# Image 0's layer-1 planes made inside layer 0's last group, two of its tiles ahead of the last mix, and input loads and seams of image 0 issued at other places

## The chip, the cores and the metric

The kernel is one launch on one core of a Trainium2 chip. The metric is device time in microseconds, the median of several runs. The program is written engine by engine: TensorE (PE; its weight loads are listed as PEld), VectorE (DVE), ScalarE (ACT), GpSimd (POOL) and SyncE (SP), which issues nearly all DMAs. Each engine runs its own list in order, and semaphores tie the lists together.

## The reference

Four residual layers act on x of shape (4, 32, 128, 128), float32. What they compute, cut to the part that the change touches (`_gn` is a group norm with 16 groups of two channels):

```python
# layer 0
x = x + instance_norm(einsum('oc,bchw->bohw', w1, |gabor(_gn(x))|) + b1)
#   gabor: each of 4*32 planes convolved with 24 complex 15x15 filters, magnitude of each, H and W swapped
# layer 1
x = x + conv5x5(_gn(x), weight)      # 32 -> 32 channels, reflect padding (written with FFTs)
# layer 2
x = x + depthwise3x3(_gn(x), kernels made by a small MLP from the image's channel means)
# layer 3
x = x + dht(truncate16(dht(_gn(x)) * weights))
```

## The kernel before, in words

**Layout.** The four images lie in SBUF as `X`, 128 partitions (32 channels by 4 phases of the pixel grid) by 4 x 4096 float32. Matmuls read float16 pairs: a value is a high part plus a low part, and three products (high-high, high-low, low-high) replace one float32 product.

**Layer 0** is a loop over 16 groups (`NG`, four quarters of each image) of 16 bodies (`CQ`, two channels each), 256 bodies in all. A body convolves patches that SP loads from planes in DRAM (`patches`), ScalarE squares the sums, VectorE adds them (`powers`), ScalarE takes roots, VectorE splits the magnitudes into high and low parts (`split`), and TensorE multiplies them with `w1` into the two banks `py` (`mix`). The mix of body t is issued behind the convolution of body t+1. Each VectorE body also copies the next weights `w1x` (line 1109, one instruction per body, a good clock for the loop); GpSimd's side work is released by that counter, `w1x_ready`. At the end of a group ScalarE copies `py` into `X` (`group_out`), and early in the next group VectorE clears `py` (line 1126) and takes statistics.

**Image 0's first two groups** run while its own planes and the other images' input are still on their way. SP's list (lines 521 to 547) puts behind the patches of body n: half planes and the first part of each seam for n = 9 to 14; `later_input`, twelve loads of 512 KB that bring images 1 to 3 into `X`, for n = 16 to 27; six `seam` writes at n = 20, 23, 26, 28, 29, 30; the layer-1 weights `lw` at n = 24. SP issues the patches of body n about two bodies ahead. VectorE takes the statistics of image b in group 1, two pieces a body, and waits for that image's four loads first (`xt_in[b - 1]`, before bodies 18, 22 and 26). The patches of group 2 wait for all six seams.

**In group 14** GpSimd makes the layer-1 input of images 0 and 1 (layer 0's output normalised, plus the normalised x, lines 721 and 722), one 512-pixel chunk a body, and VectorE takes image 0's statistics. In group 15 VectorE takes image 1's.

**The end of layer 0** (before): the last body's squares, roots and splits; the last mix; `y_out` on ScalarE. Only then are image 0's planes `PH[:, 0]` made, in two parts (the first 18 rows, then the rest): ScalarE writes the high part, VectorE normalises into `t32`, subtracts, and copies the reflected borders (lines 1218 to 1225 and 412 to 416). VectorE then computes image 3's layer-0 statistics.

**Layer 1** takes 8 tiles of 512 pixels an image, in pairs (`tile_pair`, line 1701), image after image (`k` = 0 to 3). Tile n of the running count uses two of six banks in turn (four of `pc`, two of `py`): tiles 0 and 1 lie in `pc`, tile 2 in `py`. VectorE adds each tile to `X` (line 1320). While image k runs, the planes of image k+1 are made: small sums (`stats`, `normalise`), then `high_part` on ScalarE (high part, then `t32`), then `low_part` and `reflect` on GpSimd. For image 1 the GpSimd work is queued behind `x1` of images 2 and 3 (line 753), and that behind ScalarE's normalising of these two images in place (line 886), which waits for image 3's statistics. Layers 2 and 3 follow.

## Time and profile before

| | |
|---|---|
| time, median of 3 runs | 2442.03 us (2440.96 to 2444.59) |
| the profiled execution's own time | 2450.35 us |
| its span, first to last instruction | 2448.5 us |
| mean granted TensorE clock | 0.981 of full speed |
| PE busy | 2311.5 us, 94% |
| DVE busy | 1820.7 us, 74% |
| ACT busy | 1629.9 us, 67% |
| POOL busy | 302.9 us, 12% |
| DMA | 529.78 MB, 216 GB/s over the span |

All times of the trace are us from the first instruction of the profiled execution. A line such as L1701 is a line of the kernel before. In a timeline, a bracket holds how long the engine had been idle and what released it; "issue" means that the profile shows nothing it waited for. A clock of 1.00 is 2.4 GHz, 0.50 is 1.2 GHz.

### The profile page before, as it was taken

Reading aid. Unit: us, or ns where it says so; the run is one execution under the profiler, and the core shown is the slowest. Engines: PE = TensorE matmul, PEld = TensorE weight load, DVE = VectorE, ACT = ScalarE, POOL = GpSimd, SP = SyncE. Lnnn points to the kernel's source line nnn. Section 1 sums busy time; section 2 is a strip of 40 time slices with the busy share of each in tenths; the row PEclk is TensorE's granted clock in tenths of the full one; section 3 lists DMA queues with packets and bytes.
Section 4 is the critical chain, followed back from the end, with each engine's and each line's share of the span. In section 5 each row is a group of like instructions: output and inputs, shape, how many; then the busy total and the mean of one; then the engine's idle time right before and its main releaser. Section 6 shows DMA issues by size and latency. Waiting matters only on the chain.

```text
span 2448.5 us, 180744 instructions
## 1 busy us (share of the span) xinstructions
PE 2311.5 (94%) x80428; PEld 1517.3 (62%) x80428; DVE 1820.7 (74%) x3307; ACT 1629.9 (67%) x2941; POOL 302.9 (12%) x215
## 2 busy tenths in 40 slices
PE   4899899999999999999999999999999998899876
PEld 2565566666666666666666666666656665575465
DVE  7667788877777777677777776767688777676778
ACT  3676677777777777777777777777777774122170
POOL 0100021111000000000000000000033003432304
PEclk9999999999999999999999999999999998899997
DMA  6799889998888898878888888998778781100123
GB/s 205 246 276 273 263 261 305 308 289 222 234 261 272 261 262 263 239 220 234 259 272 262 261 264 239 258 253 223 220 201 212 218 225 59 61 4 3 49 75 140
DMA packets 163015, 529.78 MB, mean 216 GB/s; under 512 B 40208, under 2 KB 41164, under 8 KB 162000
## 3 DMA queue, kind: packets, MB, share of 16 engines
q1 hardware_dynamic: 162672, 528.05, 72.8%
q8 instruction: 85, 1.39, 0.2%
q14 instruction: 34, 0.28, 0.0%
q0 software_dynamic: 224, 0.06, 0.0%
HBM read 460.14 MB, written 67.80 MB: 216 GB/s over the span
## 4 chain that ended last, share of the span: by engine, by line
PE 83%; DVE 7%; DMA 3%; SPq 2%; issue 2%; ACT 1%; POOL 1%; DVEq 0%; ACTq 0%; POOLq 0%
PE pc L1589 25%; PE pc L1574 21%; PE py L1618 9%; PE pn L1605 7%; PE pw L1605 6%; PE pc L1701 4%; PE pc L1717 3%; PE pn L1576 2%; PE pw L1576 2%; DMA patch<-planes_d 2%; PE py L1701 2%; DMA X<-xt 1%; SPq L487 1%; POOL X L753 1%; DVE mhl L1098 1%
## 5 line engine op out<-in xcount | busy, mean ns | idle before, releaser
L1589 PE MATMUL pc<-patch,fwx 64*32 64x512 f16 x24576 | 840.1, 377 | 24.9 <-ACT pc L803 13.8
L1092 DVE TENSOR_TENSOR sqr<-sqr,sqi 128x512 f32<-128x512 f32 x768 | 486.0, 688 | 424.9 <-ACT sqi L812 403.9
L1574 PE MATMUL pc<-patch,fwx 64*32 64x512 f16 x12288 | 728.3, 379 | 3.6 <-DMA patch<-planes_x 3.6
L1100 DVE TENSOR_TENSOR mhl<-mag,mhl 128x512 f16<-128x512 f32 x768 | 621.6, 809 | 26.3
L1589 PEld LDWEIGHTS pc<-patch,fwx 64*32 64x32 f16 x24576 | 449.6, 92 | 258.4 <-issue 43.1
L1574 PEld LDWEIGHTS pc<-patch,fwx 64*32 64x32 f16 x12288 | 416.4, 92 | 262.1 <-issue 50.6
L820 ACT ACTIVATE mag<-sqr 128x512 f32<-128x512 f32 x768 | 458.2, 631 | 23.5 <-DVE sqr L1092 23.4
L1605 PE MATMUL pn<-patch,fwx 64*32 64x512 f16 x6144 | 434.4, 380 | 0.4 <-issue 0.4
L1605 PE MATMUL pw<-patch,fwx 64*32 64x512 f16 x6144 | 434.0, 380 | 0.0
L1576 PE MATMUL pn<-patch,fwx 64*32 64x512 f16 x6144 | 389.6, 380 | 1.1 <-issue 1.1
L1576 PE MATMUL pw<-patch,fwx 64*32 64x512 f16 x6144 | 386.2, 378 | 0.0
L803 ACT ACTIVATE pc<-pc 128x512 f32<-128x512 f32 x512 | 299.3, 585 | 119.4 <-PE pn L1576 103.1
L1098 DVE CAST mhl<-mag 128x512 f16<-128x512 f32 x768 | 337.2, 439 | 43.7 <-ACT mag L820 43.5
L1618 PE MATMUL py<-mhl,w1x 64*32 64x512 f16 x9264 | 309.5, 377 | 14.7 <-DVE mhl L1100 5.4
L811 ACT ACTIVATE sqr<-pn 128x512 f32<-128x512 f32 x256 | 153.0, 597 | 231.3 <-PE pn L1605 231.3
L1618 PEld LDWEIGHTS py<-mhl,w1x 64*32 64x32 f16 x9264 | 177.5, 92 | 94.7 <-issue 32.5
L808 ACT ACTIVATE sqr<-pc 128x512 f32<-128x512 f32 x256 | 153.3, 599 | 120.3 <-PE pc L1589 120.3
L1605 PEld LDWEIGHTS pn<-patch,fwx 64*32 64x32 f16 x6144 | 178.4, 92 | 62.0 <-issue 2.3
L1605 PEld LDWEIGHTS pw<-patch,fwx 64*32 64x32 f16 x6144 | 178.2, 92 | 53.2
L1576 PEld LDWEIGHTS pw<-patch,fwx 64*32 64x32 f16 x6144 | 192.9, 92 | 1.0
L1576 PEld LDWEIGHTS pn<-patch,fwx 64*32 64x32 f16 x6144 | 182.4, 92 | 0.5
L815 ACT ACTIVATE sqi<-pc 128x512 f32<-128x512 f32 x256 | 157.8, 616 | 0.0
(225 smaller groups left out, 2215.0 us busy)
## 6 DMA issues: line engine op xcount, KB each, us to landing
patch<-planes_x SPq DMA_DIRECT2D x1024, 136.5 KB, 4.3
patch<-planes_d SPq DMA_DIRECT2D x1024, 136.5 KB, 2.9
patch<-planes_d SPq DMA_DIRECT2D x256, 546.0 KB, 5.6
planes_d<-HL SPq DMA_DIRECT2D x12, 714.0 KB, 7.2
X<-xt SPq DMA_DIRECT2D x16, 512.0 KB, 7.8
out<-X SPq DMA_DIRECT2D x32, 256.0 KB, 2.6
planes_d<-HL SPq DMA_DIRECT2D x16, 374.0 KB, 6.2
planes_x<-HL SPq DMA_DIRECT2D x6, 714.0 KB, 7.1
```

The costliest lines, as they stand in the source:

```text
L803: nc.scalar.activation(odd_bank[ri], re_bank[ri], ACT.Identity).then_inc(seeded, 1)
L808: nc.scalar.activation(sqr[:, 0, :], re_bank[0], ACT.Square)
L815: nc.scalar.activation(sqi[:, 1, :], odd_bank[1], ACT.Square).then_inc(square_done, 1)
L820: nc.scalar.activation(mag[:, ORDER[i], :], sqr[:, ORDER[i], :], ACT.Sqrt).then_inc(mag_done, 1)
L1092: nc.vector.tensor_tensor(sqr[:, p, :], sqr[:, p, :], sqi[:, p, :], ALU.add).then_inc(power_done, 1)
L1098: nc.vector.tensor_copy(mhl[:, par, 0, ORDER[i], :], mag[:, ORDER[i], :]).then_inc(mag_hi, 1)
L1100: ins = nc.vector.tensor_tensor(mhl[:, par, 1, ORDER[i], :], mag[:, ORDER[i], :], mhl[:, par, 0, ORDER[i], :], ALU.subtract)
L1574: nc.tensor.matmul(quadrant(re_bank[ri], half, img), fwx[rows, buf, wt, 4 + 2 * kt + ri, :], moving, start=first, stop=kt == wt == 1)
L1576: last = nc.tensor.matmul(quadrant(c_bank[ri], half, 1 - img), fwx[rows, buf, wt, 8 + 2 * kt + ri, :], moving, start=first, stop=False)
L1589: last = nc.tensor.matmul(quadrant(bank, half, img), fwx[64 * t:64 * t + 64, buf, wt, 2 * kt + ri, :], window(buf, img, t, half, h, 4 * kt ...
L1605: last = nc.tensor.matmul(quadrant(c_bank[ri], half, 1 - img), fwx[64 * t:64 * t + 64, buf, wt, 12 + ri, :], window(buf, img, t, half, h, ...
L1618: last = nc.tensor.matmul(py[32 * phase:32 * phase + 32, half, :], w1x[rows, of, wt, unit, :], mhl[rows, of, h, tile, :], start=False, sto ...
```

## The change

Image 0's layer-1 planes get a home of their own, `plane0`, in the region `HL` that layer 0's staging no longer needs; GpSimd makes them in eight chunks during bodies 0 to 7 of group 15 (normalise, cast, subtract), and copies the borders behind them. TensorE runs tiles 0 and 1 of image 0 before the last mix, once the last squares have been read out of the banks. ScalarE normalises image 2 in place before `y_out`, then makes image 1's planes, and only then normalises image 3. GpSimd's order becomes x1 of image 2, planes of image 1, x1 of image 3. Image 1's sums move to the end of group 15, ahead of image 3's. Image 3's copy of x lands in `PH[:, 0]`, loaded after `y_out`, so image 2's planes wait for x1 of image 3, and the layer-3 weights wait for image 0's tiles. In SP's list of image 0, `later_input` moves one body earlier, the seams move to n = 18, 22, 28, 29, 30, 30, and `lw` to n = 27.

```diff
+        plane0 = HL[:, 0:2 * PR1 * PC1].rearrange("p (h r w) -> p h r w", h=2, w=PC1)
+        chunk0 = hl_flat[:, PR1 * PC1:PR1 * PC1 + CHUNK]
+        xin3 = PH[:, 0, :, :, :].rearrange("p h r w -> p (h r w)").bitcast(F32)[:, 0:NPIX]
+
+        def planes(k):
+
+            return plane0 if k == 0 else PH[:, k % 2, :, :, :]
...
+        INJOB = 5
+        LASTJOB = 4 + 2 * B
 
         def job(k):
-            return (INJOB - 1, INJOB + 1, INJOB + 2, INJOB + 4, INJOB + 3, INJOB + 5, INJOB + 6, INJOB + 7)[k]
+            return (3, 4, 6, 8, 7, 9, 10, 11)[k]
...
+            return int(k == 1) if JOBS[k][0] == 1 else (JOBS[k][1] + 1) % B
...
-            REST = (20, 23, 26, 28, 29, 30)
+            REST = (18, 22, 28, 29, 30, 30)
...
-                elif 16 <= n < 28:
-                    later_input(n - 16)
-                if n in REST:
-                    seam(REST.index(n), SEAM, BLOCK[0][1], half_out[1])
-                if n == CQ + 8:
+                elif 15 <= n < 27:
+                    later_input(n - 15)
+                for i, at in enumerate(REST):
+                    if n == at:
+                        seam(i, SEAM, BLOCK[0][1], half_out[1])
+                if n == CQ + 11:
                     sp.wait_ge(w1_split, 1)
...
-            for b in range(2, B):
-                sp.wait_ge(x1_part, NCH * (b - 1))
-                sp.dma_start(xin[b % 2], xn[:, b * NPIX:(b + 1) * NPIX]).then_inc(xn_in[b % 2], 16)
+            sp.wait_ge(x1_part, 2 * NCH)
+            sp.dma_start(xin[1], xn[:, 2 * NPIX:3 * NPIX]).then_inc(xn_in[1], 16)
             sp.wait_ge(y_out, NG + 1)
+            sp.dma_start(xin3, xn[:, 3 * NPIX:4 * NPIX]).then_inc(xn_in[0], 16)
             sp.dma_start(v1s[:, :], v1).then_inc(v_in, 16)
...
+            gp.wait_ge(x1_part, 2 * NCH)
+            gp.wait_ge(norm_ready, job(0) + 1)
+            for i in range(NCH):
+                gp.wait_ge(w1x_ready, (NG - 1) * CQ + i + 2)
+                hi, lo = [plane0[:, h, 1 + 8 * i:9 + 8 * i, 1:1 + WR] for h in range(2)]
+                pixels = chunk0.rearrange("p (r w) -> p r w", w=WR)
+                link(nc.gpsimd.tensor_scalar(chunk0, X[:, i * CHUNK:(i + 1) * CHUNK], rstd[:, 0:1], shift[:, 0:1],
+                                             ALU.mult, ALU.add))
+                ins = nc.gpsimd.tensor_copy(hi, pixels)
+                if i < NCH - 1:
+                    link(ins)
+                    link(nc.gpsimd.tensor_tensor(lo, pixels, hi, ALU.subtract))
+                else:
+                    ins.then_inc(hi_done, 2)
+                    gp.wait_ge(hi_done, 2)
+                    nc.gpsimd.tensor_tensor(lo, pixels, hi, ALU.subtract).then_inc(lo_done, 1)
+                    gp.wait_ge(lo_done, 1)
+            reflect(nc.gpsimd, plane0, link).then_inc(bordered, 1)
+
+            def x1(b, signal, add_in):
+
+                gp.wait_ge(signal, 16 * (NCH + 1))
+                gp.wait_ge(in_done, b - 1)
+                for i in range(NCH):
+                    part = slice(i * CHUNK, (i + 1) * CHUNK)
+                    xb = X[:, b * NPIX:(b + 1) * NPIX][:, part]
+                    nc.gpsimd.tensor_tensor(xb, xb, add_in[:, part], ALU.add).then_inc(x1_done, 1)
...
-            for b in range(2, B):
-                gp.wait_ge(xn_in[b % 2], 16 * (NCH + 1))
-                gp.wait_ge(in_done, b - 1)
-                for i in range(NCH):
-                    part = slice(i * CHUNK, (i + 1) * CHUNK)
-                    xb = X[:, b * NPIX:(b + 1) * NPIX][:, part]
-                    nc.gpsimd.tensor_tensor(xb, xb, xin[b % 2][:, part], ALU.add).then_inc(x1_done, 1)
-            for k in range(2 * B):
+            x1(2, xn_in[1], xin[1])
+            low_part(1)
+            x1(3, xn_in[0], xin3)
+            for k in range(2, 2 * B):
...
+            def normal_in_place(b):
+
+                xb = X[:, b * NPIX:(b + 1) * NPIX]
+                nc.scalar.activation(xb, xb, ACT.Identity, bias=shift[:, b:b + 1],
+                                     scale=rstd[:, b:b + 1]).then_inc(in_done, 1)
+
+            act.wait_ge(norm_ready, 3)
+            normal_in_place(2)
...
                 b = JOBS[k][1]
-                if k and k < B:
+                if k < B:
                     root(job(k), 1)
                 act.wait_ge(norm_ready, job(k) + 1)
                 if k >= 2:
                     act.wait_ge(tile_done, TILES_BEFORE[k - 1])
-                if k >= 1:
-                    act.wait_ge(lo_done, k)
+                if k == 2:
+                    act.wait_ge(x1_done, 2 * NCH)
+                act.wait_ge(lo_done, k)
                 xb = X[:, b * NPIX:(b + 1) * NPIX]
                 r, sh = rstd[:, column(k):column(k) + 1], shift[:, column(k):column(k) + 1]
-                parts = ((0, FIRST_ROWS - 1, hi_first), (FIRST_ROWS - 1, HR, hi_done)) if k == 0 else ((0, HR, hi_done), )
-                for r0, r1, signal in parts:
-                    nc.scalar.activation(PH[:, k % 2, 0, 1 + r0:1 + r1, 1:1 + WR],
-                                         xb[:, r0 * WR:r1 * WR].rearrange("p (r w) -> p r w", w=WR),
-                                         ACT.Identity, bias=sh, scale=r).then_inc(signal, 1)
-                if k:
-                    nc.scalar.activation(t32[:, :], xb, ACT.Identity, bias=sh, scale=r).then_inc(hi_done, 1)
-
-
-            high_part(0)
+                nc.scalar.activation(PH[:, k % 2, 0, 1:1 + HR, 1:1 + WR], xb.rearrange("p (r w) -> p r w", w=WR),
+                                     ACT.Identity, bias=sh, scale=r).then_inc(hi_done, 1)
+                nc.scalar.activation(t32[:, :], xb, ACT.Identity, bias=sh, scale=r).then_inc(hi_done, 1)
+
+
+            high_part(1)
             root(INJOB, 1)
             act.wait_ge(norm_ready, INJOB + 1)
-            for b in range(2, B):
-                xb = X[:, b * NPIX:(b + 1) * NPIX]
-                nc.scalar.activation(xb, xb, ACT.Identity, bias=shift[:, b:b + 1],
-                                     scale=rstd[:, b:b + 1]).then_inc(in_done, 1)
-            for k in range(1, 2 * B):
+            normal_in_place(3)
+            for k in range(2, 2 * B):
...
-            ve.wait_ge(y_out, NG + 1)
-            ve.wait_ge(norm_ready, job(0) + 1)
-            for r0, r1 in ((0, FIRST_ROWS - 1), (FIRST_ROWS - 1, HR)):
-                part = slice(r0 * WR, r1 * WR)
-                ins = nc.vector.tensor_scalar(t32[:, part], X[:, part], rstd[:, 0:1], shift[:, 0:1], ALU.mult, ALU.add)
-                if r0 == 0:
-                    link(ins)
-                    ve.wait_ge(hi_first, 1)
-                else:
-                    ins.then_inc(hi_done, 1)
-                    ve.wait_ge(hi_done, 2)
-                ins = nc.vector.tensor_tensor(PH[:, 0, 1, 1 + r0:1 + r1, 1:1 + WR],
-                                              t32[:, part].rearrange("p (r w) -> p r w", w=WR),
-                                              PH[:, 0, 0, 1 + r0:1 + r1, 1:1 + WR], ALU.subtract)
-                if r0 == 0:
-                    link(ins)
-                    reflect(nc.vector, PH[:, 0, :, :, :], link, bottom=False).then_inc(first_rows, 1)
-                else:
-                    ins.then_inc(lo_done, 1)
-                    ve.wait_ge(lo_done, 1)
-                    reflect(nc.vector, PH[:, 0, :, :, :], link, top=False).then_inc(bordered, 1)
-
-            group_stats(NG - 1)
-            ve.wait_ge(group_stat, 2 * NG)
-            link(nc.vector.bn_aggr(mv[:, 0, :], bst[:, (B - 1) * NCH:B * NCH, :].rearrange("p n s -> p (n s)")))
-            moments_of(mv, 1)
+                elif run == 6:
+                    ve.wait_ge(in_stat, NCH)
+                    aggregate(mv, 1, bst[:, NCH:2 * NCH, :])
+                    moments_of(mv, 1)
...
                     evict(0, 0, 2)
-                    finish_norm(INJOB, 1, norm_ready, first=B - 1)
-                    sums(1)
+                    normalise(1)
+                    group_stats(NG - 1)
+                    ve.wait_ge(group_stat, 2 * NG)
+                    link(nc.vector.bn_aggr(mv[:, 0, :], bst[:, (B - 1) * NCH:B * NCH, :].rearrange("p n s -> p (n s)")))
+                    moments_in_psum()
                     evict(0, 2, 4)
-                    normalise(1)
+                    finish_in_psum(INJOB, B - 1)
...
-            pe.wait_ge(maghl_done, NG * CQ + 1)
-            pe.wait_ge(w1x_ready, NG * CQ + 1)
-            mix(1, True)
...
-                                                PH[rows, k % 2, h, row:row + 8, x + g % 2:x + g % 2 + WR],
+                                                planes(k)[rows, h, row:row + 8, x + g % 2:x + g % 2 + WR],
...
-                if k == first == 0:
-                    pe.wait_ge(first_rows, 1)
-                elif first == (0 if k else 2):
+                if first == 0:
                     pe.wait_ge(lo_done, k + 1)
                     pe.wait_ge(bordered, min(k + 1, B + 2))
...
+                if k == 0:
+                    pe.wait_ge(square_done, NG * CQ * TILES0 + 2)
                 tiles(k, 0, 2)
                 if k == 0:
-                    stats(INJOB, 1)
+                    pe.wait_ge(maghl_done, NG * CQ + 1)
+                    pe.wait_ge(w1x_ready, NG * CQ + 1)
+                    mix(1, True)
+                    stats(job(1), 1)
+                    pe.wait_ge(y_out, NG + 1)
                 elif k + 1 < B:
                     stats(job(k + 1), 1)
                 tiles(k, 2, 2)
                 if k == 0:
-                    stats(job(1), 1)
+                    stats(INJOB, 1)
```

Left out are the removed semaphores `hi_first` and `first_rows`, the removed `top` and `bottom` options of `reflect`, and `sp.wait_ge(tile_out, FREE + TILES)` ahead of the loads of `w3`.

## Rows read from the trace of the kernel before

**Rows 1.** The page, chain that ended last, shares of the span.
```profile
PE 83%; DVE 7%; DMA 3%; SPq 2%; issue 2%; ACT 1%; POOL 1%; DVEq 0%; ACTq 0%; POOLq 0%
```

**Rows 2.** Timeline of PE, layer 0's end and between images (start, duration, instruction, idle).
```profile
2027.43 0.84 PE L1618 MATMUL py<-mhl,w1x 64*32 64x512 f16 x24 [1.80 <-issue]
...
2083.86 0.59 PE L1701 MATMUL pc<-PH,lwl 64*32 64x512 f16 x6
2096.12 1.06 PE L1701 MATMUL py<-PH,lwh 64*32 64x512 f16 x16 [11.67 <-issue]
```

**Rows 3.** The chain in order of time, 1960 to 2200 (start, duration, what).
```profile
2034.76 1.20 ACT X L857
...
2040.64 12.64 PE pc L1701 x259
...
2108.28 0.31 PE pn L1532 x2
...
2119.18 10.05 PE pc L1701 x333
```

**Rows 4.** Busy time by engine in a 5 us stretch; PEclk, DMA share, GB/s last.
```profile
2040.00:2045.00 5.00, 4.36 (x88) 1.78 (x96) 4.90 (x5) 0.00 (x0) 0.00 (x0) 0.50 0.02 3
```

**Rows 5.** Timeline of POOL behind layer 0's end.
```profile
2062.34 9.97 POOL L753 TENSOR_TENSOR X<-X,HL 128x512 f32<-128x512 f32 x8 [161.55 <-ACT X L886]
...
2082.13 7.48 POOL L732 TENSOR_TENSOR PH<-t,PH 128x4096 f16<-128x4096 f32 x1
```

**Rows 6.** Waits of DVE, 150 to 330 (us in total, times, longest).
```profile
DVE sqr L1092 <- DMA X<-xt: 20.9, 3, 9.7
```

**Rows 7.** Timeline of DVE in group 1.
```profile
183.38 0.22 DVE L1109 COPY w1x<-w1hl 128x256 f16<-128x256 f16 x1
...
203.75 1.90 DVE L1092 TENSOR_TENSOR sqr<-sqr,sqi 128x512 f32<-128x512 f32 x3 [8.87 <-DMA X<-xt]
...
275.27 1.90 DVE L1092 TENSOR_TENSOR sqr<-sqr,sqi 128x512 f32<-128x512 f32 x3 [9.65 <-DMA X<-xt]
...
300.75 0.22 DVE L1109 COPY w1x<-w1hl 128x256 f16 x1
```

**Rows 8.** Timeline of SP: the load of n = 19.
```profile
192.13 0.59 SPq L505 DMA_DIRECT2D X<-xt  x1
```

**Rows 9.** Tile X, 160 to 330: the twelve loads from issue to landing.
```profile
DMA to landing us min/median/max: 6.0/9.7/13.2
```

**Rows 10.** Timeline of ACT: last square of layer 0; image 1's high part.
```profile
2026.47 0.62 ACT L815 ACTIVATE sqi<-pc 128x512 f32<-128x512 f32 x1
...
2068.82 3.81 ACT L874 ACTIVATE PH<-X,shift,rstd 128x4096 f16<-128x4096 f32 x1 [0.42 <-DVE shift L986]
```

**Rows 11.** Timeline of DVE: eviction of tile 1; start of image 1's sums.
```profile
2053.30 3.06 DVE L1320 SCALAR_TENSOR_TENSOR X<-pc,lscale,X 64x512 f32<-64x512 f32 x4 [1.21 <-PE pc L1701]
...
2067.34 0.16 DVE L979 COPY red<-pn 128x2 f32<-128x2 f32 x1
```

**Rows 12.** Groups by shape on POOL, whole span (busy us, mean ns, idle before).
```profile
L721 POOL TENSOR_SCALAR X<-X,rstd,shift 128x512 f32<-128x512 f32 x16 | 15.7, 982 | 184.3 <-DVE shift L1006 118.7 <-DVE w1x L1109 65.5
...
L660 POOL CAST HL<-wload 128x704 f16<-128x704 f32 x8 | 6.9, 866 | 87.1 <-DVE w1x L1109 87.1
```

**Rows 13.** Timeline of DVE: w1x copies of groups 14 and 15, one a body.
```profile
1784.55 0.64 DVE L1109 COPY w1x<-w1hl 128x256 f16<-128x256 f16 x1
...
1794.75 0.22 DVE L1109 COPY w1x<-w1hl 128x256 f16<-128x256 f16 x1
...
1842.55 0.22 DVE L1109 COPY w1x<-w1hl 128x256 f16 x1
...
1858.14 0.22 DVE L1109 COPY w1x<-w1hl 128x256 f16 x1
...
1952.33 0.22 DVE L1109 COPY w1x<-w1hl 128x256 f16 x1
...
1967.46 0.22 DVE L1109 COPY w1x<-w1hl 128x256 f16 x1
```

26 lines of the change are left out of this document (9 added, 17 removed).

## The prediction

> **What bounds the kernel now.** I read the chain of waits by shares first: TensorE has 83% of it and nothing else over 7% [rows 1]. So a change is worth the idle and the slow clock that it takes from TensorE's list. I then looked for TensorE's holes. Two places hold those that this change touches.
>
> The first is the end of layer 0. TensorE ends the last-but-one mix at 2027.43 + 0.84 = 2028.27 and starts image 1's tiles at 2096.12 [rows 2], 67.85 us for one mix and one image. In it: no tile before 2040.64, because planes, borders and `y_out` follow one another behind the last mix; a first pair of tiles of 12.64 us where a warm one takes 10.05 [rows 3], at a granted clock of 0.50, the lower level [rows 4]; and 11.67 us of nothing between image 0 and image 1 [rows 2], the queue on GpSimd: x1 of two images (10 us each), then image 1's low part from 2082.13 and its borders [rows 5]. That idle costs again, as image 1's first pair runs from 2096.12 to 2108.28, 12.16 us instead of 10.05 [rows 2, 3].
>
> The second is group 1. VectorE waits 20.9 us in three pieces for loads into `X` [rows 6], and its one-a-body instruction goes from 183.38 to 300.75 in 13 bodies [rows 7]. A regular body takes 15.13 / 2 = 7.57 (1952.33 to 1967.46) [rows 13], so 117.4 - 98.4 = 19.0 us are lost here, and TensorE, which feeds on VectorE's sums two steps later, loses them with it.
>
> **The change part by part, from the profiled execution.** It took 2450.35 us, 2448.5 of them span; that is 8.3 above the median of 2442.03, and I take differences from it to the median unscaled.
>
> *Layer 0's end.* From 2028.27 on TensorE now has: a pair of tiles at once, since the last square leaves its bank at 2026.47 + 0.62 = 2027.09 [rows 10] and the planes are there, 10.05; the last mix, twice the 24 matmuls of 0.84 less overlap, 1.4 [rows 2], its splits long done; a small sum, 0.3; then tile 2 needs `py`, so `y_out`, 1.20 [rows 3], plus two hand-offs less the small sum, 1.1; tiles 2 to 7 as before, from 2053.28 to 2084.45, 31.2. Sum 44.1 instead of 67.85: 23.8 us. If image 1's planes are ready, its first pair runs warm: 2.1 more. Together 25.9.
>
> Are they? Tile 1 is done at 2038.3, evicted by 2041.4 (3.06), tile 0's statistics 0.7 more, sums to high part 2068.82 - 2067.34 = 1.5 [rows 10, 11]: high part from 2043.6. Two image-sized ScalarE instructions of 3.8 [rows 10]: 2051.2. GpSimd from low part to TensorE's start took 2096.12 - 2082.13 = 14.0 [rows 2, 5]: 2065.2. Image 0's tiles end at 2028.27 + 44.1 = 2072.4. That is 7 us of slack, and TensorE's own work is late next. GpSimd must be free by 2051: x1 of image 2 (10 us) waits for ScalarE's normalising (3.8 us behind the last root, about 2029) and ends near 2043; its x load, issued as before behind the last patches, is now alone. Behind image 1's planes come x1 of image 3 until about 2075, then image 2's planes, which ScalarE starts only after image 1's first pair, near 2086: hidden. On SP the load of image 3's x stands ahead of v1 and v2, which nobody reads before image 1's tile 4; without that cover it would be one load of 2 MB. The layer-3 weights move a few us and are read six images later. VectorE loses image 0's planes (some 10 us) and gets nothing new. What I cannot see is the clock: after the 1.80 us of "issue" [rows 2] TensorE now works on. If the clock falls all the same, the first pair takes 12.64: 2.6 lost.
>
> *Group 15 on GpSimd.* Eight chunks of three instructions beside VectorE. A normalise of 512 takes 0.98, a cast of 704 takes 0.87 [rows 12], a two-input one 1.25 [rows 5]: about 3 us a body, against two instructions in group 14. There two bodies take 1858.14 - 1842.55 = 15.59 against 15.13 in group 15 [rows 13]: 0.23 a body, 1.8 for eight. The first chunk falls where VectorE clears `py`; in group 14 that body took 10.20 (1784.55 to 1794.75) [rows 13], 2.6 over, with two chunks at once. I take 1.5 for one chunk. Sum 3.3; ends 0 (hidden in VectorE's idle) and 21 (all eight bodies like that one). I stay near the pairs, since seven of eight bodies are of their kind. The borders, some 6 us of GpSimd in its later bodies, cost nothing: nobody needs them for 50 us.
>
> GpSimd's presence in group 14 shows as those 0.23 a body. The Trainium skill (GPSIMD Engine Reference, Specifications) says that it shares its SBUF interfaces with VectorE and contends with instructions in a two-port mode or with two SBUF inputs. By that rule all three instructions of a chunk collide with casts, subtracts and the sums of squares, half as much again as in group 14: the sum would be 5 rather than 3.3.
>
> *The input loads.* The load of n = 19 was issued at 192.13 [rows 8]; VectorE stood from 203.75 - 8.87 = 194.9 until 203.75 [rows 7], so it landed 11.6 after its issue, needed after 2.8. One body earlier gives 7.57: the wait becomes 1.3, and 2.1 for the twelfth load (9.65 - 7.57). VectorE is 74% busy, so it idles 2.0 in any body: both hide. Gained: 18.5 - 2 x 2.0 = 14.5; the third wait was 2.4 and hardly counts. Against it: while VectorE stood, the queue emptied. Landings went from 6.0 to 13.2 [rows 9]; kept full, the queue makes patches or the last loads later, and I take the spread from the median, 13.2 - 9.7 = 3.5. The double seam at n = 30, which group 2's patches wait for, I put at 1. Net 10. Ends: 17 (the 19.0 but for two) and -1 (patches take the place of the loads, and the seams cost). Moving the seams and `lw` out of the full stretch is in this figure.
>
> Sum: 25.9 - 3.3 + 10 = 32.6. Profiled execution 2450.35 - 32.6 = 2417.8; median 2442.03 - 32.6 = **2409.4**.
>
> **Rivals.**
> A, *the queue eats the early gain*: group 1 is limited by DMA and not by the order of loads. For it: landings of 13.2 with the queue full. Against: all other causes, late patches among them, now cost 19.0 - 14.5 = 4.5 in these bodies. Gain 25.9 - 3.3 + 0: 2419.4. Chance 0.17.
> B, *GpSimd slows group 15 in earnest*: 2.6 in each of eight bodies, 21. For it: the body at 1784.55. Against: the pairs of 15.59. Gain 25.9 - 21 + 10 = 15: 2427. Chance 0.06.
> C, *image 1's planes are late again*, by a hand-off I overlooked on ScalarE or GpSimd: 7 us of slack, then the old gap of up to 11.7 and its slow clock. With half of it, 6 + 2: 2417. Chance 0.09.
> D, *slower*: GpSimd's dependent chunk, 3.1 us, holds VectorE's splits for its whole length, the mix behind them stands, and TensorE's clock falls in each body (a pair cost 2.6 at the low level), some 1 us more: 4.1 x 8 = 33, against 25.9, with nothing from group 1: 2449. It decides from 25.9 / 8 = 3.2 us a body. Chance 0.02.
> That the planes aren't ready before the last mix can't be: they end some 50 us earlier.
>
> **How the numbers follow.** The forecast has 0.66: its own terms, 25.9 (-2.6), 3.3 (1 to 6) and 10 (3 to 17), give 2401 to 2421. The range reaches over A and C and leaves out B and D: 2400 to 2423. A measurement of this kernel tells 0.2%, 5 us, from no change. Faster 0.96, same 0.02, slower 0.02 (all of D).
>
> **What would show it.** Right: in the profile of the changed kernel TensorE shows two tiles of `plane0` ahead of the last `py` matmuls, no idle over 2 us from there to image 1, and image 1's first tile about 44 us behind the last-but-one mix; a clock of 1.00 through it; VectorE without waits of over 3 us for `X`; 13 bodies of group 1 in some 107 us; pairs of group 15's first half near 15.6. Wrong: a TensorE wait on GpSimd's borders before image 1 (C); `w1x` intervals of 10 in group 15 (B, D); patch waits in group 1 that add up to what the loads gave (A).

## The result, and the profile after

The changed kernel takes 2427.89 us (median of 15 runs, 2415.58 to 2439.12) where the kernel before took 2441.4 in the same series: ratio 0.9945, 95% interval 0.9932 to 0.9959, so 13.5 us faster (10.0 to 16.6). Forecast were 32.6 us and a time of 2409 in a range of 2400 to 2423. It is faster, but by less than half of the forecast, and outside the range. A second series on another chip gave 2428.30 (6 runs), ratio 0.9935 (0.9914 to 0.9957).

The profiled execution of the changed kernel took 2439.12 us (span 2437.0), again one of the long ones; the one before took 2450.35 against a median of 2442.03. So I don't compare spans below, but three stretches, each between two instructions that both kernels have.

The page of the changed kernel: busy time, and the chain that ended last.

```profile
PE 2312.0 (95%) x80428; PEld 1522.7 (62%) x80428; DVE 1822.8 (75%) x3287; ACT 1625.5 (67%) x2939; POOL 333.3 (14%) x249
...
PE 82%; DVE 7%; DMA 4%; issue 2%; SPq 2%; ACT 1%; DVEq 0%; ACTq 0%
```

Against [rows 1] TensorE's share went from 83 to 82% and that of DMA from 3 to 4%: the engine that bounds is the same, and something waits more for transfers.

**Layer 0's end.** TensorE's timeline of the changed kernel (start, duration, instruction, idle before it and what ended it):

```profile
2033.50 0.64 PE L1708 MATMUL pc<-HL,lwh 64*32 64x512 f16 x16 [0.88 <-ACT sqi L843]
...
2043.33 1.58 PE L1629 MATMUL py<-mhl,w1x 64*32 64x512 f16 x48
...
2046.25 0.64 PE L1708 MATMUL py<-HL,lwh 64*32 64x512 f16 x16 [1.02 <-ACT X L894]
...
2054.56 0.39 PE L1708 MATMUL py<-HL,lwh 64*32 64x512 f16 x1 [2.41 <-issue]
...
2089.78 0.41 PE L1708 MATMUL pc<-PH,lwh 64*32 64x512 f16 x6 [1.00 <-issue]
...
2095.99 0.41 PE L1708 MATMUL pc<-PH,lwl 64*32 64x512 f16 x8 [2.05 <-issue]
...
2140.56 0.38 PE L1543 MATMUL pn<-mom,cst 128*128 128x2 f32 x2 [1.73 <-DVE mom L1003]
```

The order is the one that was forecast: two tiles from `plane0` (HL), the last mix, 1.02 us for `y_out`, then tile 2, 12.75 us behind the first pair's start (forecast 10.05 + 1.4 + 0.3 + 1.1 = 12.85). The 11.67 us between image 0 and image 1 in [rows 2] are gone; image 1's first pair starts at 2080.70 with no idle ahead of it, and its borders had been finished by GpSimd at 2070.5. New are three stretches of idle time for which no semaphore is to blame. The clock falls behind the two long ones, and just ahead of the first one the DMA engines are full (the same columns as in [rows 4]):

```profile
2047.00:2051.00 4.00, 4.00 (x160) 2.64 (x151) 3.40 (x13) 2.34 (x2) 1.82 (x2) 1.00 1.01 365
2055.00:2059.00 4.00, 4.00 (x96) 2.21 (x88) 2.10 (x3) 1.35 (x1) 2.57 (x1) 0.57 0.02 4
2096.00:2100.00 4.00, 4.00 (x88) 2.13 (x95) 2.47 (x12) 1.99 (x2) 0.00 (x0) 0.57 0.03 8
```

A granted clock of 0.57 is a mean over a stretch at mostly the lower level, 1.2 GHz, and TensorE gets 96 and 88 matmuls into 4 us instead of 160. The whole stretch, from VectorE's last `w1x` copy of layer 0 (2028.46 before, 2034.32 after) to the sums ahead of image 2's tiles (2152.27 before, 2140.56 after), went from 123.81 to 106.24: 17.6 us where 25.9 were forecast.

**Group 15.** VectorE's timeline of the changed kernel, the `w1x` copy that it makes once a body:

```profile
277.58 0.22 DVE L1140 COPY w1x<-w1hl 128x256 f16 x1
...
1917.18 0.22 DVE L1140 COPY w1x<-w1hl 128x256 f16<-128x256 f16 x1
1926.18 0.22 DVE L1140 COPY w1x<-w1hl 128x256 f16<-128x256 f16 x1
1933.26 0.22 DVE L1140 COPY w1x<-w1hl 128x256 f16 x1
...
1949.18 0.22 DVE L1140 COPY w1x<-w1hl 128x256 f16 x1
...
2034.32 0.22 DVE L1140 COPY w1x<-w1hl 128x256 f16 x1
```

From the group's first copy to its last are 2034.32 - 1917.18 = 117.14 us; before they were 2028.46 - 1914.86 = 113.60. The chunks on GpSimd cost 3.5 (forecast 3.3).

**The first groups.** Waits of the changed kernel, 150 to 330 us (us in total, times, longest), on TensorE and, as the largest of VectorE's besides those for `sqi`, the one for ScalarE's magnitudes:

```profile
PE pc L1600 <- DMA patch<-planes_d: 12.1, 12, 1.8
PE pc L1600 <- ACT pc L831: 2.5, 3, 1.1
```
```profile
DVE mhl L1129 <- ACT mag L848: 3.6, 9, 0.7
```

TensorE's waits of the kernel before in the same stretch:

```profile
PE pc L1589 <- ACT pc L803: 12.5, 5, 5.9
PE pc L1589 <- DMA patch<-planes_d: 2.4, 3, 1.3
```

VectorE's 20.9 us of waits for `X` [rows 6] are gone, as forecast, and with them 10.0 of the 12.5 us in which TensorE waited for ScalarE to free a bank. But TensorE now waits 12.1 us for patches, in 12 small pieces, where it waited 2.4 in 3 before. Its waits add up to 14.8 us, and to 14.9 before. The twelve loads of `X` land later than in [rows 9], though each is issued one body earlier:

```profile
DMA to landing us min/median/max: 8.7/13.0/14.8
```

The 27th copy is at 277.58; before it was at 277.08. Of the 10 us nothing is to be seen in this execution.

### The profile page after: what moved, and what is told of

Its sections match the earlier page's. It is cut to its first block, busy times and chain, and to the rows that moved or that the text cites. A ratio compares the mean times of both kernels' runs of the same rounds, so it can differ in the third digit from the quotient of the medians.

```text
span 2437.0 us, 180764 instructions
## 1 busy us (share of the span) xinstructions
PE 2312.0 (95%) x80428; PEld 1522.7 (62%) x80428; DVE 1822.8 (75%) x3287; ACT 1625.5 (67%) x2939; POOL 333.3 (14%) x249
## 4 chain that ended last, share of the span: by engine, by line
PE 82%; DVE 7%; DMA 4%; issue 2%; SPq 2%; ACT 1%; DVEq 0%; ACTq 0%
PE pc L1600 25%; PE pc L1585 20%; PE py L1629 9%; PE pn L1616 7%; PE pw L1616 6%; PE pc L1708 5%; DMA patch<-planes_d 4%; PE pc L1724 3%; PE py L1708 2%; PE pn L1587 2%; PE pw L1587 2%; SPq L489 1%; DVE mhl L1131 1%; DVE mhl L1129 1%; DVE xhl L1418 1%
## 5 line engine op out<-in xcount | busy, mean ns | idle before, releaser
L1131 DVE TENSOR_TENSOR mhl<-mag,mhl 128x512 f16<-128x512 f32 x768 | 631.7, 823 | 26.3
L848 ACT ACTIVATE mag<-sqr 128x512 f32<-128x512 f32 x768 | 458.5, 631 | 10.2 <-DVE sqr L1123 10.0
```

The lines of the kernel that those rows point to most:

```text
L848: nc.scalar.activation(mag[:, ORDER[i], :], sqr[:, ORDER[i], :], ACT.Sqrt).then_inc(mag_done, 1)
L1131: ins = nc.vector.tensor_tensor(mhl[:, par, 1, ORDER[i], :], mag[:, ORDER[i], :], mhl[:, par, 0, ORDER[i], :], ALU.subtract)
```

## The experiments

All versions were timed in rounds, each on one chip and beside the kernel before; versions of one round share its runs.

**1. The early part alone.** The kernel before with the new list of input loads, seams and `lw`, and nothing else.

```
-            REST = (20, 23, 26, 28, 29, 30)
+            REST = (18, 22, 28, 29, 30, 30)
-                elif 16 <= n < 28:
-                    later_input(n - 16)
+                elif 15 <= n < 27:
+                    later_input(n - 15)
-                if n == CQ + 8:
+                if n == CQ + 11:
```

> The kernel before, with only the change in SP's list of image 0: the twelve input loads one body earlier, the seams at n = 18, 22, 28, 29, 30, 30, the layer-1 weights at n = 27. My theory now (group 1 is limited by what the DMA queue moves, so the wait only changes its name): within 3 us of the kernel before, about 2440, with VectorE's waits for X gone and about as much more of TensorE's waits for patches. Rival, the step of the prediction: 10 us faster, 2431.

Measured: 2444.22 us (12 runs) against 2444.38, ratio 0.9998 (0.9984 to 1.0013). The early part is worth nothing, within 4 us either way. The 10 us of the forecast are therefore not there, and the layers' seam (the end of layer 0 and group 15) has to carry the whole gain.

**2. The seam of the layers alone.** The changed kernel with the old list in its place (the diff of number 1, backwards).

> The changed kernel with SP's list of image 0 as before, so only the part at the end of layer 0. If the early part gives nothing, this is as fast as the changed kernel, 2428 +- 3. Rival: the early part helps by 10 and this one is at 2438; or it harms, and this one is at 2420.

Measured: 2425.87 us (6 runs), ratio 0.9923 (0.9901 to 0.9944): all of the gain and no less than the whole change. In its profile the stretch at layer 0's end takes 105.10 us, group 15 118.04, with idle stretches by "issue" of 1.15, 2.42 and 2.05 us again.

**3. Large loads spread over the tiles.** The changed kernel; image 3's input (2 MB) goes in four pieces, each behind one tile, and layer 3's loads each behind a tile of image 1.

```
+            for i in range(4):
+                if i:
+                    sp.wait_ge(tile_out, FREE + i + 1)
+                sp.dma_start(xin3[:, part], xn[:, ...]).then_inc(xn_in[0], 16)
...
+                sp.wait_ge(tile_out, FREE + TILES + 2 * kt + 1)
                 sp.dma_start(WL[:, kt, 0, :], w3[kt]).then_inc(w3_in, 16)
+                sp.wait_ge(tile_out, FREE + TILES + 2 * kt + 2)
                 sp.dma_start(WL[:, kt, 1, :], w3n[kt]).then_inc(w3_in, 16)
...
```

Left out are GpSimd's wait for all four pieces and the same spreading of the three other loads of layer 3.

> The changed kernel with the load of image 3's x in four pieces, the later three each behind a further tile of image 0, and each of the seven loads of layer-3 data behind a tile of image 1. Theory: TensorE's idle of 2.4, 1.0 and 2.0 us called issue, in the two stretches where a block of loads fills the DMA engines, is TensorE without instructions, because the q8 instruction packets wait behind the loads; spread, the idle and the slow clock behind it go: 6 to 8 us faster than the changed kernel, 2420, with no issue idle over 1 us from tile 2 of image 0 to image 2. Rival: the idle comes from a first pass through that code, whatever the loads do: same holes, same time.

Measured: 2426.56 us (6 runs), ratio 0.9918 (0.9896 to 0.9940); stretch 102.65. The clock stayed at 1.00, but seven small idle stretches are left beside and behind the pieces of 512 KB, 1.4 us the longest, 4.0 in all. The direction fits the theory of starved instruction fetch, the expected size does not: pieces of 512 KB still stall.

**4. One chunk instead of eight.** The changed kernel, seven of GpSimd's eight chunks left out (that part of image 0's planes is not made).

```
             for i in range(NCH):
                 gp.wait_ge(w1x_ready, (NG - 1) * CQ + i + 2)
+                if i < NCH - 1:
+                    continue
```

A memset of the planes stands ahead of the loop; the last chunk and the borders stay.

> The changed kernel without seven of the eight chunks that GpSimd makes of image 0's planes in group 15 (one memset ahead of the group instead; the borders stay), so image 0's layer 1 is computed from zeros. Theory: group 15 gives back the 4.0 us that its 16 bodies got longer: 2424, w1x copies of the group as far apart as in the kernel before. Rival: the cost lies in something else, such as the copies of the borders: no change.

Measured: 2426.56 us (6 runs), ratio 0.9927 (0.9902 to 0.9952). The median doesn't resolve it. The trace does; the same copies as shown above, in this version:

```profile
1902.85 0.22 DVE L1143 COPY w1x<-w1hl 128x256 f16<-128x256 f16 x1
...
1917.28 0.22 DVE L1143 COPY w1x<-w1hl 128x256 f16 x1
...
1932.40 0.22 DVE L1143 COPY w1x<-w1hl 128x256 f16 x1
...
2016.58 0.22 DVE L1143 COPY w1x<-w1hl 128x256 f16 x1
```

Group 15 takes 113.73, as before (113.60). The first pair of bodies took 1933.26 - 1917.18 = 16.08 with the chunks and 14.43 without, 1.65 more; the second pair 15.92 against 15.12, 0.8 more. So the longer group 15 is the price of GpSimd's chunks, and not of the borders, which are still copied here.

**5. A dose of loads where nothing needs them.** The kernel before; the four loads of layer 3's weights (2 MB) are made a second time in layer 1's third image, where TensorE ran warm and evenly.

```
+            sp.wait_ge(tile_out, FREE + 2 * TILES + 3)
+            sp.wait_ge(w3_in, 64)
+            for kt in range(2):
+                sp.dma_start(WL[:, kt, 0, :], w3[kt]).then_inc(w3_in, 16)
+                sp.dma_start(WL[:, kt, 1, :], w3n[kt]).then_inc(w3_in, 16)
```

VectorE's wait for these weights, much later, counts the second set as well.

> The kernel before, with four loads of 512 KB (the second convolution's weights, already there) made a second time in layer 1's third image, where TensorE's stream was even and the queues nearly empty; nothing waits for them there. Theory (TensorE's own instruction fetch waits behind large transfers on the same 16 DMA engines): one or two new idle stretches of TensorE of 1 to 2.5 us each with no semaphore behind them, a lower granted clock for some microseconds after the longer one, and 2 to 5 us on the time. Rival (the stalls in the changed kernel come from the seam's own semaphores or from the code's layout): no new gap, time within 1 us of before.

Measured: 2444.04 us (12 runs), ratio 1.0000 (0.9985 to 1.0015), so no more than 4 us. The first of the added loads on SP; TensorE's stall right behind them; and the stretches around it, all from this version:

```profile
2155.03 0.33 SPq L590 DMA_DIRECT2D wload<-w  x1
```
```profile
2162.90 0.38 PE L1706 MATMUL pc<-PH,lwh 64*32 64x512 f16 x1 [1.48 <-issue]
```
```profile
2150.00:2155.00 5.00, 5.00 (x196) 4.11 (x184) 4.45 (x15) 2.40 (x2) 0.00 (x0) 1.00 0.04 8
2156.00:2161.00 5.00, 5.00 (x172) 3.13 (x158) 4.12 (x8) 4.30 (x2) 0.62 (x1) 1.00 0.99 362
```

TensorE runs 196 matmuls in 5 us ahead of the loads and 172 beside them, and then stands for 1.48 us with no semaphore behind it. Nothing else was changed, and nothing waits for these loads there: a stall of this kind can be made with loads alone. From the sums at 2146.22 to the end of the span this version takes 298.7 us, the kernel before 296.2 from the same place, and the four other versions with the same code from there on (numbers 1, 8, 9 and 10) 295.6 to 296.9: some 2.5 us for 2 MB, which the timed runs can't resolve. The lower clock that was expected didn't come: it stayed at 1.00 here, as it did in the changed kernel behind the stall of 1.00 us.

**6. Layer 3's loads in layer 2.** The changed kernel with one number changed.

```
-            sp.wait_ge(tile_out, FREE + TILES)
+            sp.wait_ge(tile_out, FREE + 4 * TILES + 1)
```

> The changed kernel, with only the 3.4 MB of loads for layer 3 (weights, trig table, two row tables) issued in the first image of layer 2 in place of behind image 0's last tile. Theory (instruction fetch behind loads): the idle stretches at 2088.8 and 2094 (1.0 and 2.05 us) and the low clock after them go, image 1's tiles take some 55 us in place of 59.5, and the stretch from the last mixing weights to the normalisation's sums is 4 to 5 us shorter than 106.2, so about 101.5; a smaller price comes back in layer 2, where TensorE issues half as many instructions, 0 to 2 us; time 2424 (2422 to 2427). Rival (the stalls belong to the code there): stretch stays at 105 to 106, time 2428.

Measured: 2423.21 us (6 runs), ratio 0.9915 (0.9893 to 0.9938); stretch 2121.8 - 2019.7 = 102.1. Both stalls of image 1 are gone. The one of image 0 stays, 8 us behind its own load:

```profile
2031.60 0.33 SPq L575 DMA_DIRECT2D PH<-xn  x1
```
```profile
2039.81 0.39 PE L1708 MATMUL py<-HL,lwh 64*32 64x512 f16 x1 [2.27 <-issue]
```

**7. Image 3's input in paced pieces as well.** Eight pieces of 256 KB, each issued when the one ahead has landed.

```
-            sp.dma_start(xin3, xn[:, 3 * NPIX:4 * NPIX]).then_inc(xn_in[0], 16)
+            for i in range(NCH):
+                if i:
+                    sp.wait_ge(xn_in[0], 16 * (NCH + i))
+                part = slice(i * CHUNK, (i + 1) * CHUNK)
+                sp.dma_start(xin3[:, part], xn[:, ...]).then_inc(xn_in[0], 16)
```

> As the run before, and image 3's 2 MB input load is cut into eight pieces of 256 KB, each issued when the one ahead has landed, so that the queues are never full. Theory: the stall of 2.4 us at 2052 goes as well and the clock stays at 1.00 there, the stretch comes to 98 to 99.5 us; time 2420 to 2422. Rival (any byte costs, paced or not): stalls only spread out, stretch 101 to 102, time as the run before. A third: image 3's input comes late (some 24 us for the eight pieces), its statistics wait, and the time is longer by several us.

Measured: 2424.90 us (6 runs), ratio 0.9920 (0.9895 to 0.9944); stretch 100.6, and no idle time by "issue" over 0.6 us is left between the first pair and image 2. The bytes are the same, so it isn't the bytes by themselves that stall TensorE. Three things changed with the edit, though: the size of a load, the wait between two of them, and the packets, 2 KB each instead of 16 KB. Which of them does it was not separated. Image 3's input lands 0.55 us after GpSimd is ready for it, which nothing waits for. GpSimd's wait for all eight pieces is left out above.

**8. A dose in the first groups.** The kernel before, with four copies of 512 KB from one place in device memory to another beside the loads of bodies 16 to 19.

```
                 elif 16 <= n < 28:
                     later_input(n - 16)
+                    if n < 20:
+                        sp.dma_start(out[:, ...], xt[:, ...]).then_inc(saved, 16)
```

The later waits for `saved` count the four copies as well.

> The kernel before, with four copies of 512 KB each from one place in device memory to another (nothing reads them) added to the DMA queues beside the input loads of layer 0's second group. Theory A (the DMA engines themselves bound the first groups from 180 to 310 us, so that the order of the transfers is worth nothing): 2 MB at the 276 GB/s of that stretch, 7.6 us more on the time (5 to 8). Theory B (there is slack in the queues, the late loads are a matter of order): 0 to 2 us.

Measured: 2445.90 us (12 runs), ratio 1.0008 (0.9993 to 1.0023): 2.0 us (-1.7 to 5.6) where 7.6 (5 to 8) were expected if bandwidth bound. The stretch 180 to 270, first in this version, then in the kernel before:

```profile
180.00:270.00 90.00, 83.98 (x2968) 52.07 (x2952) 63.17 (x120) 61.28 (x116) 0.00 (x0) 0.98 1.02 296
```
```profile
180.00:270.00 90.00, 81.94 (x2904) 51.20 (x2896) 62.97 (x119) 61.15 (x115) 0.00 (x0) 0.98 1.00 276
```

The engines moved 296 GB/s instead of 276 with the same busy share of 1.0, and VectorE's waits for `X` stayed (19.3 us against 20.9). So a DMA share of 1.00 did not mean that no more bytes could go. That speaks against my rival A in its plain form, the queues at their bandwidth: its 7.6 us lie outside the interval, though not the lowest of its range. The copies run from device memory to device memory, so how loads into SBUF would have fared is not shown.

**9. and 10. The halves of the early part.** The kernel before with only the input loads one body earlier, and with only the seams and `lw` in their new places.

> The kernel before, with only image 0's later input loads one body earlier (bodies 15 to 26). In profiled executions so far the old list took 27.5 us for bodies 15 to 18, 46.2 for 18 to 24 and 23.8 for 24 to 26 (mean of four), the new list 24.5, 51.4 and 16.6 (mean of six). Theory 1 (the loads' place gives, and the patches, which queue behind loads that now run eight bodies ahead of their use, take back): bodies 15 to 18 about 24.5, 24 to 26 about 17, and 18 to 24 above 49; time 0 to 5 us under before. Theory 2 (what takes back are the seams and the weight load in their new places): 18 to 24 stays at 46, and the time is 8 to 10 us under before.

> The kernel before, with only the seams (bodies 18, 22, 28, 29, 30, 30) and the late weight load (three bodies later) in their new places. Theory 1: nothing before body 24 that can be told from before (27.5 and 46.2), the weight load's 1 MB gone from bodies 24 to 26, time within 2 us of before. Theory 2 (their new places cost): bodies 18 to 24 rise to 50 or more with the X waits as before, time 3 to 6 us over before.

Measured: loads only 2444.75 us (12 runs), ratio 1.0008 (0.9992 to 1.0025); seams only 2438.75 (12 runs), 0.9994 (0.9979 to 1.0009). With the loads alone the `X` waits vanish and patch waits come in their place; waits of 150 to 330 us, TensorE, loads only:

```profile
PE pc L1589 <- DMA patch<-planes_d: 5.1, 7, 1.4
PE pc L1574 <- DMA patch<-planes_x: 3.8, 3, 2.3
```

Bodies 15 to 18, 18 to 24 and 24 to 26 take 25.4, 53.1 and 19.2 us here, the course of Theory 1.

With the seams alone VectorE's waits for `X` are still there, 13.2 us, and patch waits are 0.3:

```profile
DVE sqr L1093 <- DMA X<-xt: 13.2, 3, 6.7
```

**11. Seams behind the input loads.** Number 7 with the seams moved from bodies 18 and 22 to where all input loads have been issued.

```
-            REST = (18, 22, 28, 29, 30, 30)
+            REST = (26, 27, 28, 28, 29, 30)
```

> The changed kernel with image 3's input in eight paced pieces and layer 3's loads in layer 2, and with the seams in bodies 26, 27, 28, 28, 29 and 30, behind the last input load. If the patches of bodies 18 to 24 wait behind the two seams in bodies 18 and 22 (0.7 MB each), bodies 18 to 24 come from 51.4 to 47 to 49 us and the time to 2420; if they wait behind the twelve input loads, 51 stays and the time is 2423 to 2425 as with the other order. A third: the last seams land late, the third group waits, and the time is over 2427.

Measured: 2422.97 us (5 runs), ratio 0.9928 (0.9906 to 0.9950). Bodies 18 to 24 take 52.5 us, and 53.7 in number 13, which is the same version; with the seams among them they take 51.2 as a mean. It isn't the seams that delay the patches there.

In this version the seam of the layers is clean; SP's line, TensorE's last one, and three stretches:

```profile
2036.47 21.36 SPq L579 DMA_DIRECT2D PH<-xn  x8
```
```profile
2122.28 0.38 PE L1548 MATMUL pn<-mom,cst 128*128 128x2 f32 x2 [1.72 <-DVE mom L1008]
```
```profile
2038.00:2042.00 4.00, 4.00 (x158) 2.75 (x148) 2.71 (x11) 3.09 (x2) 1.08 (x1) 1.00 0.39 115
2046.00:2050.00 4.00, 4.00 (x146) 2.36 (x135) 3.26 (x5) 0.61 (x1) 3.31 (x1) 1.00 0.26 75
2080.00:2084.00 4.00, 4.00 (x160) 2.61 (x152) 3.55 (x11) 0.21 (x2) 0.00 (x0) 1.00 0.02 4
```

The DMA share is 0.39 and 0.26 where it was 1.01, and the clock 1.00 in all three. The stretch is 2122.28 - 2024.57 = 97.7 us. That is 26.1 less than the 123.8 of the kernel before, and 25.9 was the forecast; but it is the shortest of three profiles with paced input, which give 23.8 less as a mean (table below). From the first pair of tiles to image 1 it takes 43.5 us (2023.76 to 2067.28), 44.2 and 44.6 in the other two, where the forecast had 44.1.

**12. and 13. The changed kernel and number 11 on one chip.**

> The changed kernel once more, as it is, on the same chip as the next run. Theory (instruction fetch behind loads costs what the trace shows): as in its first profile the stretch from the last mixing weights to the second sums is 105 to 107 us, its idle stretches with no semaphore behind them add up to some 5.4 us, and its median is 5 to 8 us above the next run's, ratio to before near 0.9945. Rival (the stalls differ from one execution to the next and cost nothing in the median): within 2 us of the next run's.

> The changed kernel with image 3's input in eight paced pieces, layer 3's loads in layer 2 and the seams behind the input loads, once more. Theory: the stretch again 97 to 101 us with no idle time without a semaphore over 0.6 us, and a median 5 to 8 us under the run before this one, ratio to before 0.991 to 0.993. Rival: within 2 us of it.

Measured: changed kernel 2428.30 us (2422.28 to 2434.33, 6 runs), ratio 0.9935 (0.9914 to 0.9957); number 11 again 2425.27 (2412.81 to 2428.26, 6 runs), ratio 0.9908 (0.9884 to 0.9931). The stretches are 104.05 (idle by "issue" 2.39 and 2.22, a little under the 105 to 107 and 5.4 expected) and 99.6 (none over 0.6), 4.4 apart; the medians 3.0 apart, less than the 5 to 8 expected and more than the rival's 2. Over all series the four timings without the stalls of image 1 (numbers 6, 7, 11, 13) have ratios of 0.9908 to 0.9928, mean 0.9918. The three with all of them are 0.9945 and 0.9935 (the changed kernel) and 0.9923 (number 2), mean 0.9934. So the versions without them beat the kernel before for certain, by some 20 us, and the changed kernel probably, by some 4 us; the intervals of single comparisons overlap, and number 2 lies among the versions without stalls. That the stalls cost 5 us rests on the traces more than on the times.

## Why the prediction was wrong

**Layer 0's end: the hand-offs right, 18.4 us where 25.9 were forecast.** The hand-offs came where the sum had them: tiles ahead of the last mix, tile 2 after 12.75 us, image 1's planes in time, the warm first pair. Rival C did not happen: the slack is 10.2 us, from 2070.5 to 2080.70, but that is with image 0's tiles held up; in number 11 it is 6.6, where 7 had been worked out. The 0.88 us ahead of the first pair, which waits for the last square to leave the bank, cost nothing against the sum: the pair starts 0.05 us behind the end of that square (2033.45), where the sum, which started from the end of a mix that the stall named below had held up, had 1.2. The step that failed is the term for tiles 2 to 7 "as before", and the same for image 1's tiles. I had asked of image 3's input load only who waits for its data, and costed the layer-3 weights, moved a few us, at nothing. The weights were beside a TensorE that stood in the kernel before (issued at 2082.25, they ran in its hole of 11.67 us), and are beside a working one now. Image 3's input was issued together with image 2's at 2014.4 before, 4 MB in layer 0's last bodies, and had a stall of this kind there already: the 1.80 us of "issue" ahead of the last-but-one mix [rows 2], which the prediction read past. All six profiles of that order have it, 1.5 to 2.1 us; with the 2 MB of image 2 alone there the changed kernel has none. By profile:

```
us, last w1x copy of layer 0 to the sums ahead of image 2
before, numbers 1, 5, 8, 9, 10      123.8 123.0 123.3 122.6 122.8 122.9  mean 123.1
changed twice, numbers 2 and 4      106.2 104.1 105.1 103.5              mean 104.7
large loads spread over tiles (3)   102.7
layer 3's loads moved (6)           102.1
input paced as well (7, 11, 13)     100.6  97.7  99.6                    mean  99.3
```

The change gains 18.4 us here, and 5.4 more are lost behind the two groups of loads. That leaves 2.1 of the forecast: image 1's tiles took 55.0 to 57.2 us in the three paced profiles, where 54.1 follow from the 56.2 before less the slow first pair. Idle stretches of up to 0.3 us, again by "issue", are all that the traces show for it, and number 11 has none of them; the rest stays open. What these loads hold up is, as far as the traces tell, TensorE's instructions themselves. The page of the profile lists instruction packets as a queue of their own (q8, 85 packets of 16 KB); none of them falls between 100 and 2028 us, where TensorE repeats layer 0's bodies. Cut into microseconds, the DMA view of the changed kernel has one such packet at 2036, 2040 and 2044, then none until 2052, then 2055, 2059 and 2063. These are its lines for 2036 to 2045 and for 2045 to 2052 (queue: packets, MB, share of 16 engines):

```profile
q8 instruction: 3, 0.05, 2.1%
...
q1 hardware_dynamic: 112, 1.84, 70.3%
```

One packet in 4 us ahead, then none for 8 us, the last six of them beside the 2 MB load of 2046.22, and TensorE, out of instructions, stands from 2052.16 to 2054.56. At the second place the packets are at 2082, 2087 and 2093, and the stalls at 2088.8 and 2093.9; in number 11, with pieces of 256 KB, at 2034, 2039, 2042 and 2045, with no stall. In number 5's dose they are at 2154 and then 2160, and the stall ends at 2162.90. That loads alone make the stall (5), and that the same bytes in small paced pieces don't (7), is shown. That the packets of q8 carry TensorE's instructions is what their rhythm says, and one regularity more: over all profiles 20 idle stretches of 1 to 3 us by "issue" lie between 2000 and 2200 us, and every one ends 2.3 to 2.6 us after a packet of q8 has started (2052.2 and 2054.56 above), the first such packet behind layer 0's loop or one that came 5 us or more after the last. No record names the engine of these packets, so the link rests on this timing.

The Trainium skill (Runtime: NRT & Kernel Launch, Instruction fetch mechanics) says that each engine's sequencer fetches its instructions over a DMA queue of its own, in blocks of 16 KiB or 256 instructions, and that the cost is mostly hidden. The trace agrees with the size of the blocks, and roughly with their rhythm: 160 matmuls and 151 weight loads in 4 us (the stretch from 2047) would be one block in 3.3 us, an estimate by the page's 256, and where TensorE runs the packets of q8 come some 4 us apart. It does not agree with "mostly hidden" beside a 2 MB load, where a block that came 4 us late went with a stall of 2.41 us; here the measurement decides.

In the changed kernel the load of 2 MB went as 16 KB packets (112 of them are 1.84 MB), eight for each of the 16 engines. The Trainium skill (DMA: Bandwidth & Descriptors, Queues, rings and completion order) says that an engine takes turns between queues, but drains a whole packet of typically 9 to 17 descriptors before it turns. If what the trace calls a packet is one descriptor there, an engine's eight fit into one turn, and the fetch waits for the whole load; that is an estimate from the page, and the trace agrees as far as the fetch came when 1.84 of the load's 2.1 MB had run, 6 to 7 us behind its issue. No view here shows where a turn ends. The loads of 512 KB went as packets of 4 KB and stalled TensorE too, when several were issued at once (numbers 5 and 2), so the 16 KB packet is not needed for a stall.

**Group 15: 3.3 forecast, 3.5 measured**, and 4.0 as a mean over the profiles (eight with chunks, 117.1 to 118.1, mean 117.7; six without, 113.3 to 114.3, mean 113.7). The size held better than its terms: the first pair, where VectorE clears `py`, cost 1.65 in three profiles and 3.3 in the other five (1.5 taken), and the next three pairs 0.1 to 1.2 each, where I had taken 0.46 from group 14. Misses both ways cancel in part, so the 3.3 was partly luck. The body of 10.20 was not a price for eight, though (rival B). By the rule of the Trainium skill (GPSIMD Engine Reference, Specifications) the sum was 5; the measured 4.0 lies between the two, and the runs can't say which operand rule makes it.

**The input loads: 10 forecast, nothing found (0.5 less, 3.9 less to 3.2 more).** The step that failed is "kept full, the queue makes patches later, and I take 3.5". The local calculation was right on what it looked at: the `X` waits vanished with loads one body earlier (number 9 shows it alone). What I charged for the other side was too small. Without VectorE's two pauses the loads' own landing grew from 9.7 to 13.0 us (median), which is 3.3 of the 7.57 us of lead, and TensorE waits for patches in 12 places. The 13 bodies of group 1 took 114.3 us, 117.4 before, where 107 was to show that the forecast is right. Bodies by stretch, us, means of profiled executions:

```
                                          15 to 18   18 to 24   24 to 26   sum
old loads (before, numbers 2 and 5)         27.5       46.1       23.5     97.1
new loads (7 profiles, seams as changed)    24.2       51.2       16.8     92.2
new loads alone (9)                         25.4       53.1       19.2     97.8
old loads, new seams and lw (10)            27.2       47.2       17.5     91.8
new loads, seams behind them (11, 13)       24.0       53.1       16.9     94.0
```

The gain of 3.3 and 6.7 at the two waits is there, and 5.1 come back between them. What is left, 4.9, is less than one execution differs from the next (body 48 is reached at 433 to 448 us with the same order); number 9's profile, with the loads alone, has nothing left of it, and the timed runs don't show it. So this is the course of rival A, the queue eating the early gain, which I gave 0.17: its sign "patch waits that add up to what the loads gave" is what the profile shows: 9.7 us more of them against 10.0 less of waits for ScalarE. Its reason, however, was probably not bandwidth: 2 MB more cost 2.0 us (at most 5.6) and not 7.6 (number 8). Why patches come late beside loads of 512 KB each and not beside 2 MB of copies stays open. A queue that serves in order would do it, and would fit the 3.3 us longer landings; I did not isolate it. From number 10 the weight load `lw` in body 24 seems to hold up group 1's last wait (bodies 24 to 26 at 17.5 without it), from one execution.

**The sum.** 18.4 - 4.0 + 0 = 14.4, against 13.5 measured (10.0 to 16.6). Numbers 1 and 2 show the same split by time: 0.9998 for the early part, 0.9923 for the seam.

**The range.** It ended at 2423, since rival A's 2419 was the worst that I thought likely. What was missing was a case for the main term itself being over a quarter short, with A beside it. One more thing: the profiled execution of the kernel before lay 8.3 us over its median, and part of what it showed in group 1 was its own bad luck (number 2, with the same order of loads, shows 16.6 us of `X` waits and reached body 48 6.5 us earlier). Taking its differences unscaled to the median counts on gaps that a median execution doesn't have in full.

## What to carry to other kernels

When a hole in the bounding engine is closed, ask what else ran in that hole: loads that were free beside an idle TensorE stall it once it works, even if nobody waits for their data. What worked here was to cut the 2 MB load into pieces of 256 KB, each issued when the last had landed, and to move the other loads to layer 2, where the packets of q8 come some 7 us apart instead of 4. And where the trace shows a consumer late for a load in a full queue, moving that load earlier moves the lateness to its neighbours in the queue; time such an edit by itself before you count on it.

## What the hardware showed that I had not expected

- A single load of 2 MB in one issue stalls TensorE, 6 to 8 us after its issue and with no semaphore involved: 2.41, 2.39 and 2.27 us in three profiles, 1.27 and 1.15 in two others (numbers 4 and 2). In eight paced pieces no stall over 0.3 us is left there.
- The clock doesn't follow the length of a stall alone. Behind the seven stalls of over 2 us looked at in the changed kernel (twice) and numbers 2 and 6, the granted clock of the next 4 us was 0.57, 0.57 and 0.63 in three places (stalls of 2.41, 2.05 and 2.22 us), and 1.00 in four (2.39, 2.27, 2.42 and 2.05); number 4's stall of 2.43 left it at 1.00 too. What decides it is not shown.
- A mean DMA share of 1.0 left room: 276 GB/s became 296 with copies added, and the time moved by 2.0 us at most likely, 5.6 at the upper end.
- Executions of one and the same kernel differ by up to 24 us (the changed kernel, 2415.58 to 2439.12). In the profiles with its order of loads body 26 is reached at 263 to 278 us and body 48 at 433 to 448; from body 48 to body 240 all profiles take 1466 to 1470 us.
